# Attention kernel on one core: the six transposed tiles of a head in three pairs, with another order of the queues

### What does this kernel compute?

```python
h = concatenate([tok(x), txt], axis=1)                  # (8, 544, 192), float32
a = layernorm(h)
qkv = einsum('bpv,havn->bhapn', a, w_qkv)               # 12 heads of 64
scores = einsum('bhqn,bhkn->bhqk', q, k) / sqrt(64)     # 544 x 544 for a head
out = einsum('bhqk,bhkn->bhqn', softmax(scores), v)
h = h + einsum('bpi,ij->bpj', out_by_token, w_o)
...                                                     # feed-forward, not touched
```

### What was edited?

It changes the order of the steps in the six strings, and nothing else. Tiles T0 and T1, T2 and T3, and T4 and T5 stand next to each other on TensorE, with score tiles, Q, P and Y between the pairs; the strings of ScalarE and VectorE are put in an order that goes with it.

```diff
@@ -311,12 +311,12 @@
 
 
 ATTN_STAGES = {
-    "tensor": ("S0 p2 p3 E0 p4 S1 T0 T1 S2 T2 E1 Q T3 E2 S3 P0 T4 Y E3 S4 T5 E4 P1",
-               "S0 E0 p2 p3 Q p4 E1 T0 S1 T1 S2 T2 E2 S3 T3 P0 T4 Y S4 T5 E3 E4 P1"),
-    "scalar": ("S0 p4 T0 T1 E0 S1 T2 E1 S2 Q T3 E2 S3 T4 Y E3 E4 T5 S4",
-               "S0 Q E0 E1 T0 p4 T1 S1 T2 S2 E2 T3 T4 S3 Y T5 S4 E3 E4"),
-    "vector": ("S0 S1 E0 T0 S2 T1 T2 E1 Q S3 E2 T3 T4 Y E3 S4 E4 T5",
-               "S0 E0 Q S1 T0 T1 E1 S2 T2 S3 E2 T3 T4 Y S4 T5 E3 E4"),
+    "tensor": ("S0 p2 p3 E0 p4 S1 T0 T1 S2 E1 Q T2 T3 E2 S3 P0 Y E3 S4 T4 T5 E4 P1",
+               "S0 E0 p2 p3 Q p4 E1 S1 T0 T1 S2 E2 T2 T3 S3 P0 Y S4 T4 T5 E3 E4 P1"),
+    "scalar": ("S0 p4 E0 T0 T1 S1 E1 S2 Q T2 T3 E2 S3 Y E3 T4 S4 T5 E4",
+               "S0 Q E0 p4 E1 T0 S1 T1 S2 E2 T2 T3 S3 Y T4 S4 T5 E3 E4"),
+    "vector": ("S0 S1 E0 T0 T1 S2 E1 Q T2 T3 E2 S3 Y E3 S4 T4 T5 E4",
+               "S0 E0 Q E1 S1 T0 T1 S2 E2 T2 T3 S3 Y S4 T4 T5 E3 E4"),
 }
 
 
```

### What does the profiler show before the change?

One profiled execution on the slowest core, in us unless ns is written; L12 is line 12 of the kernel. 1 busy time (PEld: TensorE's weight loads), 2 busy tenths in 40 slices (PEclk: granted clock), 3 DMA queues, 4 the chain that ended last, 5 costly groups with the idle time before them and its releaser, 6 DMA issues. The chain is left out here.

```text
span 2632.1 us, 50631 instructions
## 1 busy us (share of the span) xinstructions
PE 2463.6 (94%) x16424; PEld 2228.4 (85%) x16424; DVE 1775.5 (67%) x3345; ACT 1479.1 (56%) x3125; POOL 238.1 (9%) x371
## 2 busy tenths in 40 slices
PE   8999999977989999899999989999789999999999
PEld 8999999976878878788887878878668988898888
DVE  8988888855767767577676767767664355435543
ACT  4444444425767767677676767767564354435442
POOL 0000000000111111111111110111210011001000
PEclk9999999998999999999999999999989999999999
DMA  3000000012212222121221212122310000000000
GB/s 120 20 20 20 16 20 20 8 54 65 57 44 56 53 52 65 44 64 45 57 52 44 65 44 65 44 57 60 96 47 7 6 0 6 6 6 0 6 6 6
DMA packets 52332, 100.43 MB, mean 38 GB/s; under 512 B 9264, under 2 KB 13872, under 8 KB 50864
## 3 DMA queue, kind: packets, MB, share of 16 engines
q1 hardware_dynamic: 52144, 98.11, 14.4%
HBM read 26.49 MB, written 3.34 MB: 11 GB/s over the span
## 5 line engine op out<-in xcount | busy, mean ns | idle before, releaser
L228 PE MATMUL tok_acc<-tok_w,tok_feat 128*128 128x192 f32 x3456 | 565.5, 327 | 10.5 <-ACT tok_feat L183 10.5
L228 PEld LDWEIGHTS tok_acc<-tok_w,tok_feat 128*128 128x128 f32 x3456 | 564.0, 191 | 11.7 <-issue 10.5
L673 DVE TENSOR_REDUCE at_negmax<-at_slot 128x1 f32<-128x544 f32 (+1 forms) x480 | 341.8, 712 | 149.4 <-PE at_slot L781 148.2
L680 DVE TENSOR_TENSOR at_pt_l<-at_bank,at_pt_h 128x512 fp32r<-128x512 f32 (+3 forms) x672 | 364.0, 554 | 77.4 <-ACT at_pt_h L585 67.0
L578 ACT ACTIVATE at_prob<-at_slot,at_negmax 128x544 f32<-128x544 f32 (+1 forms) x480 | 341.5, 711 | 129.8 <-DVE at_negmax L673 128.7
L585 ACT ACTIVATE at_pt_h<-at_bank 128x512 fp32r<-128x512 f32 (+3 forms) x672 | 317.8, 488 | 116.0 <-PE at_bank L802 98.5
L802 PE MATMUL at_bank<-at_ident,at_prob 128*128 128x128 f32 (+1 forms) x1920 | 294.0, 275 | 31.4 <-DVE at_pt_l L680 29.0
L802 PEld LDWEIGHTS at_bank<-at_ident,at_prob 128*128 128x128 f32 (+1 forms) x1920 | 205.1, 131 | 71.4 <-issue 62.8
L541 POOL TENSOR_TENSOR h<-at_scaled,h 128x192 f32 (+1 forms) x288 | 162.7, 593 | 1132.9 <-ACT at_scaled L605 1132.9
L779 PE MATMUL at_slot<-at_k_s,at_q_s 128*128 128x272 f32 (+1 forms) x960 | 225.6, 317 | 22.5 <-issue 16.4
L183 ACT ACTIVATE tok_feat<-tok_turn 128x1024 f32<-128x1024 f32 x96 | 101.6, 1058 | 233.4 <-PE tok_acc L228 215.2
(11 more groups left out here) (181 smaller groups left out, 4300.7 us busy)
## 6 DMA issues: line engine op xcount, KB each, us to landing
at_k_s<-at_qk_h SPq DMA_DIRECT2D x196, 136.0 KB, 2.4
at_q_s<-at_qk_h SPq DMA_DIRECT2D x98, 136.0 KB, 2.3
at_q_s<-at_q_l SPq DMA_DIRECT2D x98, 136.0 KB, 2.4
at_q_z<-at_qk_h SPq DMA_DIRECT2D x98, 136.0 KB, 2.4
tok_x<-in_x_dram SPq DMA_DIRECT2D x40, 256.0 KB, 2.7
tok_w<-in_w_tok_dram SPq DMA_DIRECT2D x4, 1152.0 KB, 9.7
out_dram<-h SPq DMA_DIRECT2D x8, 384.0 KB, 2.7
at_prob<-in_w_qkv_dram SPq DMA_DIRECT2D x2, 1152.0 KB, 6.6
```

Source lines behind the costliest of these rows:

```text
L228: last = pe.matmul(acc[t][:, 0:D], feat[:, s, kind, jj, t * P:(t + 1) * P], w[:, k, :], start=(k == 0), stop=(k == NKU - 1))
L673: dve.tensor_reduce(negmax[0:tq, n, i:i + 1], slot_view(slot_of[step], tq, HALF), AXXY, ALU.max, negate=True).then_inc(max_ok.sem, 1)
L680: last = dve.tensor_tensor(dst, src, high.bitcast(F32), ALU.subtract)
```

### What were the times without the change?

| | before |
|---|---|
| time, median of 3 | 2633.13 us |
| profiled execution: its own time, its span | 2633.86 us, 2632.1 us |
| TensorE matmul (PE) busy | 2463.6 us, 94% |
| TensorE weight load (PEld) busy | 2228.4 us, 85% |
| VectorE (DVE) busy | 1775.5 us, 67% |
| ScalarE (ACT) busy | 1479.1 us, 56% |
| from 1300 to 1600 us (attention): PE, DVE, ACT busy | 279.49, 210.32, 212.87 us of 300 |
| granted clock of TensorE, mean | 0.985 |

### What was predicted before the run?

The prediction took TensorE to bound attention, with ScalarE and VectorE adding waits: 48 x (2.8 + 1.2) = 192 us, less some 15 us, on top of the old time gave 2810 us, range 2720 to 2870 us.

### Faster or slower?

New time over old: 1.0664, so slower.

The changed kernel takes 2807.75 us, the median of 4 runs (2806.82 to 2808.62), against 2632.84 us before in the same comparison (2632.09 to 2633.62): 174.9 us more, a ratio of 1.0664 with a 95% interval of 1.0646 to 1.0683. It is slower.

A forecast was written before the change was run, and what follows sets the result against it.

The forecast's parts named there:

- TensorE sets the pace: In attention: TensorE is busy 279.5 of the 300 us from 1300 to 1600, so any new wait lengthens the kernel.
- a chain of maximum, exponential, copy and low part: In odd heads: ScalarE and VectorE wait in turn for 9.1 us in all, costing 2.8 us per odd head.
- the exponential with its read-out: In the odd heads' sequence of waits between ScalarE and VectorE: 0.89 us each time, counted three times.
- The chain ends at the scaled copies of Y: In odd heads: transposed tile 5 has its bank only after these copies, near 1327.3, where before it started at 1324.46.
- Even stages lose 1.2 us each: In even heads: the same order around score tile 3 costs less, by estimate 1.2 us per head.
- 48 x 4.0 us: Over attention: 48 odd and 48 even heads, at 2.8 and 1.2 us, add 192 us.
- 15 us for the first and last heads: Taken off the 192 us: some 15 us for each batch's first and last heads and for switches saved.
- The rival: TensorE's transposes: five of eleven entries go and queues keep up, saving 32 us, to 2601 us; chance of faster 0.08.

### Why was the prediction right, and where its terms were off?

The change made attention slower by 174.9 us of 2632.84, mainly because ScalarE's and VectorE's new orders make exponentials, copies, low parts and maxima wait for one another in a long chain: in odd stages the copy of transposed tile 1 stands behind an exponential, and in both kinds of stage the maximum of score tile 3 stands behind the low part of tile 3 too, where it stood only behind that of tile 2. That the order of these two queues matters is shown: with TensorE's order untouched they cost 324.2 us (2956.7 against 2632.5), and with TensorE's paired order kept, another order of the two queues brought 105 of the 175 us back (2702.4).

The other 70 us are not shown to be the queues' alone, and one may not say that the pairs cost nothing. A part goes with TensorE's own order. It now asks for Q (L766) in even stages right behind score tile 2, where transposed tile 2 stood between them before. One such place, first before, then in the changed kernel:

```profile
1307.06 0.53 PE L766 MATMUL at_slot<-at_x0h,at_w0h 128*128 128x272 f32 x2 [0.40 <-ACT at_prob L578]
```

```profile
1402.37 0.52 PE L766 MATMUL at_slot<-at_x0h,at_w0h 128*128 128x272 f32 x2 [0.88 <-ACT at_prob L578]
```

Over most of attention this wait of Q was 38 to 44 us in all five kernels with TensorE's new order in even stages, whatever their queues, and 17 to 21 us in the three with the old one, so some 20 us go with it (38.3 against 20.5 in the two kernels compared). Nor could the old queues be run with the pairs: in odd stages they have ScalarE take transposed tile 4 ahead of score tile 3, while the paired order makes tile 4 only behind score tile 4, which itself waits for that exponential. By the strings the two would lock.

*TensorE sets the pace, so a new wait of it lengthens the kernel.* Right. Its matmuls are the same in number, and its busy share fell from 94% to 89%. In one odd stage of the changed kernel it waited 1.14 us for a bank and 1.27 us for a slot.

*In odd stages ScalarE and VectorE do not keep up: a chain of maximum, exponential, copy and low part takes 9.1 us, and costs 2.8 us.* The mechanism is right, link by link, and its length was too large. From the end of the low part of k (1414.39) to the last scaled copy of Y (1422.73) it took 8.3 us. The term most off is the exponential with its read-out, counted at 0.89 us three times: in the trace ScalarE's next instruction starts 0.70 to 0.71 us after the exponential does (1415.05 to 1415.76), so 0.56 us of the 0.8 lie there. The forecast added whole durations, and in the trace the next instruction of an engine starts about 0.1 us before the last one's time is up. With the odd stages alone changed the kernel lost 109.6 us, 2.28 us each.

*The chain ends at the scaled copies of Y, which free the bank for transposed tile 5.* This step missed in part: what TensorE waited for was the slot of score tile 4, freed one instruction earlier, by the exponential of score tile 3. That wait totals 80.9 us over most of attention, the one for the scaled copies 1.2 us. Taking the maximum of score tile 3 ahead of the two low parts (in even stages an extra step of VectorE moved with it) brought 74.9 us back and cut that wait to 19.0 us. Copying transposed tile 1 ahead of an exponential in odd stages brought 28.0 us back.

*Even stages lose 1.2 us each, by the same order around score tile 3.* Near in size: with them alone changed the kernel lost 65.6 us, 1.37 us each. The step is incomplete: TensorE's wait for the slot of a score tile was 26.9 us there, and its wait of Q, which the forecast did not name, 38.0 us against 20.5 before.

*48 x 4.0 us, less 15 us for the first and last heads and for saved switches, gives 2810 us.* That the total came within 2.3 us was luck, because terms cancelled. Odd stages cost 25 us less than forecast (0.52 x 48), even ones 8 us more (0.17 x 48), and the 15 us taken off had nothing to answer to: the two kinds of stage alone give 109.6 + 65.6 = 175.2 us, all of it.

*The rival: TensorE goes over from other products to transposes less often, which saves up to 32 us.* No saving shows. Before, a tile of four transposes held TensorE 0.36 us, and the first two products behind it took 0.33 us, by the timeline of the kernel before:

```profile
1320.72 0.60 PE L802 MATMUL at_bank<-at_ident,at_prob 128*128 128x128 f32 x4
...
1321.08 0.49 PE L814 MATMUL at_o<-at_pt_h,at_v_s 128*128 128x272 f32 x2
...
1321.41 0.41 PE L814 MATMUL at_o<-at_pt_l,at_v_s 128*128 128x272 f32 x2
```

Two products of this kind elsewhere start 0.25 us after the two before them, so a single tile costs 0.36 + 0.08 = 0.44 us, two of them 0.88. In the changed kernel two tiles together took 0.82 us (1422.40 to 1423.22 in an odd stage) and the first products behind them 0.34 us, so 0.91 us for the pair; the nine pairs without a wait between 1400 and 1480 us took 0.79 to 0.83 us. The weight loads' idle time ahead of the transposes, on which the rival's 32 us rested, rose from 71.4 to 95.2 us; it was no measure of a price.

The Trainium skill, in "TensorE: Matmul & The Clock Gate", section "Architectural detail: the array is 16× 32×32, not 1× 128×128", says of ScalarE and VectorE that they "are strict FIFO". This case's trace agrees for ScalarE: TensorE made transposed tile 2 from 1415.45 to 1416.08, and ScalarE sat idle 1.39 us ahead of 1417.74 for the exponential that its order put next; the copy of tile 2 came only at 1418.44.

What stays open: where the 70 us of the kernel with pairs and other queues lie. Its waits (37.8 us of Q for an exponential, 26.8 us of score products for an exponential, 24.8 us for low parts) are 40.6 us more than the two of the kernel before (28.3 and 20.5) in most of attention; some 17 of these are the wait of Q told above. Whether some order of the queues would bring paired transposes back to 2633 us is open. So is the exact share of the clock, of which more below.

### What carries over to other kernels?

Where several engines hand tiles round through a few buffers, the order of a queue off the critical engine matters as much as its load: here ScalarE was busy 56% and VectorE 67%, and reordering the two queues alone cost 12%, together with TensorE's order 6.6%. Before reordering, write down for each engine what its next instruction waits for, and add up the longest path that goes back and forth between two queues; put the step that another engine is about to need (the maximum that leads to the exponential that frees a slot) ahead of the step that is needed later. Where chains are read from a trace, take start to start: on one engine the next instruction started about 0.1 us before the last one's time was up, and from one engine to the other 0.03 to 0.04 us after it (in the changed kernel, copy to low part at 1416.38, maximum to exponential at 1417.74).

### What did the runs show of the hardware?

The granted clock of TensorE had a mean of 0.985 before, 0.977 in the changed kernel and 0.968 with the changed queues of ScalarE and VectorE alone. It did not simply follow the waits: it was 0.985 with the odd stages alone changed, at 109.6 us of loss, and 0.976 with the maximum of score tile 3 taken first, where TensorE waited less than in the changed kernel. In the changed kernel, after TensorE had waited 1.77 us near the start of a batch, two score products together took 0.66 us where two later ones of the same kind took 0.41; from 1360 to 1380 us the granted clock was 0.88, so for a part of that stretch it was at the lower of its two levels, 1.2 GHz. TensorE's timeline in the changed kernel, with lines left out:

```profile
1357.12 0.52 PE L766 MATMUL at_slot<-at_x0h,at_w0h 128*128 128x272 f32 x2 [1.77 <-ACT at_prob L578]
...
1361.00 0.66 PE L781 MATMUL at_slot<-at_k_l,at_q_z 128*128 128x272 f32 x2
...
1365.54 0.41 PE L781 MATMUL at_slot<-at_k_l,at_q_z 128*128 128x272 f32 x2
```

A mean of 0.977 over 2806.8 us puts 129 us at the lower level (2 x 0.023 x 2806.8), and 0.985 over 2632.1 us puts 79 there; even if TensorE had been the limit through all of the 50 us more, that is an estimate of 25 us lost at most. TensorE's matmuls were busy 28.3 us longer for the same count (2491.9 against 2463.6); 14.2 us of such growth came with the odd stages alone changed too (2477.8), at an unchanged clock, so it is not all the clock's. The clock is not the main cause: with the odd stages alone changed the clock stayed at 0.985, and the kernel lost 109.6 us. With the even stages alone changed it was 0.977, so a part of their 65.6 us may be the clock's.
